# Score products on half of the array's rows, and a time-mixing stage with wide readings

**Trace summary.** The page is one execution under the profiler, slowest core; times in us unless marked ns, Lnnn a source line. Parts: engine busy times, 40 slices in busy tenths (PEclk is TensorE's granted clock), DMA queues, the critical chain, the costliest instruction groups (busy, mean ns, idle before and its releaser), DMA issues.

```text
span 2244.1 us, 34039 instructions
## 1 busy us (share of the span) xinstructions
PE 1894.5 (84%) x11839; PEld 1063.5 (47%) x11839; DVE 1395.9 (62%) x2389; ACT 923.6 (41%) x1547; POOL 428.4 (19%) x216
## 2 busy tenths in 40 slices
PE   2189999999788442999999988999659999989998
PEld 2013333333345330233333346777428888867776
DVE  4488888882556683988888723111649999951112
ACT  1206666668220030266666763444312222224443
POOL 5100000000004150000000000000029999920000
PEclk9559999999887575699999998999879999979999
DMA  2220101000000002200000000000011111000000
GB/s 68 72 79 27 33 30 32 29 12 11 12 0 0 0 21 81 67 28 27 28 28 27 21 10 29 19 19 9 0 59 57 57 58 57 20 19 20 19 19 19
DMA packets 42257, 68.68 MB, mean 31 GB/s; under 512 B 7138, under 2 KB 19452, under 8 KB 42108
## 3 DMA queue, kind: packets, MB, share of 16 engines
q1 hardware_dynamic: 42108, 66.75, 9.4%
HBM read 43.50 MB, written 15.34 MB: 26 GB/s over the span
## 4 chain that ended last, share of the span: by engine, by line
PE 62%; DVE 15%; POOL 11%; issue 6%; DMA 3%; ACT 1%; SPq 1%; POOLq 0%; DVEq 0%; ACTq 0%; PEldq 0%
PE ps L606 11%; PE ps L1218 10%; POOL ssm_inj L1346 10%; PE ps L595 10%; PE ps L581 10%; PE ps L1210 10%; DVE attn_mx L469 4%; PE ps L1006 2%; DMA attn_KX<-attn_KS 2%; DVE attn_ln_xn_tm L97 1%; ACT attn_prob L388 1%; DVE rwkv_state L896 1%; PE ps L951 1%; PE ps L555 1%; SPq L1619 1%
## 5 line engine op out<-in xcount | busy, mean ns | idle before, releaser
L469 DVE TENSOR_REDUCE attn_mx<-ps 128x1 f32<-128x512 f32 x1056 | 664.3, 683 | 162.1 <-PE ps L581 161.2
L388 ACT ACTIVATE attn_prob<-ps 128x686 f32<-128x686 f32 x768 | 529.7, 740 | 385.6 <-PE ps L595 382.5
L581 PE MATMUL ps<-attn_KX,attn_QX 128*128 128x512 bf16 x1024 | 425.0, 418 | 79.6 <-DMA attn_KX<-attn_KS 77.4
L595 PE MATMUL ps<-attn_QX,attn_KX 128*128 128x343 bf16 x1536 | 345.6, 313 | 9.0 <-issue 6.0
L1346 POOL TENSOR_TENSOR ssm_inj<-ssm_X,ssm_Br 128x1024 f32<-128x1024 f32 x128 | 300.7, 2394 | 68.0 <-DMA ssm_Br<-ssm_BD 68.0
L1431 DVE TENSOR_TENSOR_SCAN ssm_hst<-ps,ssm_inj 128x1024 f32<-128x1024 f32 x128 | 293.1, 2290 | 22.7 <-POOL ssm_inj L1346 15.3
L1180 DVE SCALAR_TENSOR_TENSOR x<-ps,moe_gate_e,x 128x128 f32<-128x128 f32 x256 | 72.3, 344 | 374.8 <-PE ps L1218 374.6
L606 PE MATMUL ps<-attn_prob,attn_VX 128*32 128x343 f32 x3072 | 300.9, 464 | 1.3 <-ACT attn_prob L388 1.0
L1125 ACT ACTIVATE moe_hid<-ps,moe_b 128x512 f32<-128x512 f32 x256 | 175.9, 687 | 236.2 <-PE ps L1210 236.2
L1507 PEld LDWEIGHTS ps<-ssm_w_z,ssm_hst 128*128 128x128 f32 x2048 | 237.5, 193 | 61.0 <-DVE ssm_hst L1431 33.3
L581 PEld LDWEIGHTS ps<-attn_KX,attn_QX 128*128 128x128 bf16 x1024 | 101.3, 99 | 340.7 <-DVE attn_mx L469 223.5
(11 more groups left out here) (294 smaller groups left out, 1224.5 us busy)
## 6 DMA issues: line engine op xcount, KB each, us to landing
ssm_Br<-ssm_BD SPq DMA_DIRECT2D x32, 512.0 KB, 4.9
attn_A<-attn_ast SPq DMA_DIRECT2D x16, 514.5 KB, 3.5
moe_W<-L_ffn_w SPq DMA_DIRECT2D x32, 256.0 KB, 3.1
attn_QX<-attn_QS SPq DMA_DIRECT2D x32, 218.6 KB
attn_KX<-attn_KS SPq DMA_DIRECT2D x32, 200.0 KB
attn_QS<-attn_qp SPq DMA_DIRECT2D x24, 264.0 KB, 3.4
attn_KS<-attn_kp SPq DMA_DIRECT2D x24, 256.0 KB, 3.7
w_skip<-L_attn_skip_proj SPq DMA_DIRECT2D x1, 1024.0 KB
```

The source lines that it names most:

```text
L388: nc.scalar.activation(prob[n % PR][:, :, :], ps[:, 2 * (n % 2):2 * (n % 2) + 2, 0:QC], ACT.Exp)\
L469: nc.vector.reduce_max(mx[:, k % 2, k // 2:k // 2 + 1], score[k % 3], AX_X).then_inc(score_free, 1)
L581: last = nc.tensor.matmul(score[k % 3], QX[slot][:, head, tile * P:(tile + 1) * P], KX[slot][:, head // 2, half * BANK:(half + 1) * BANK], ...
L595: last = nc.tensor.matmul(bank[2 * p + e][:, 0:QC], KX[slot][:, p, kt * P:(kt + 1) * P], QX[slot][:, 2 * p + e, c * QC:(c + 1) * QC], star ...
```

**Timings so far.**

| what | value |
|---|---|
| median of three runs | 2246.08 us (2245.2 to 2246.12) |
| the profiled execution | 2246.05 us, span 2244.1 us |
| mean granted clock of TensorE | 0.901 |
| TensorE, products | 1894.5 us busy, 84% |
| VectorE | 1395.9 us, 62% |
| ScalarE | 923.6 us, 41% |
| GpSimd | 428.4 us, 19% |
| chain of waits | TensorE 62%, VectorE 15%, GpSimd 11% |

**Computes.**

```python
x = x + 0.5 * attention(layernorm(x))      # 16 heads of 8, B = 2, T = 1024, C = 128
x = x + time_mixing(layernorm(x))
x = x + 0.5 * attention(layernorm(x))
x = x + 0.5 * experts(x); x = x + state_space(x); x = x + 0.5 * experts(x)

# attention: a softmax over the keys that a mask leaves, for each head
logits = einsum('bqhd,bkhd->bhqk', q * scale, k)
a = softmax(where(key_mask, logits, -inf)); out = einsum('bhqk,bkhd->bqhd', a, v)

# time mixing: r, k, v, g, w are projections of five mixed inputs
wdec = exp(-exp(w))
def step(S, inp):
    y = einsum('bhk,bhkj->bhj', r_t, S + u[None, :, :, None] * kv)   # kv = k_t outer v_t
    S = S * wdec_t[:, :, :, None] + kv
mu, var = mean and variance of y over the 8 lanes j of a head
yn = ((y - mu) / sqrt(var + EPS)) * gamma + beta
return yn * silu(g) @ W_o
```

**Change tried.** In attention each score and logit product takes the 64 partitions of its head's side, `side(head)`, instead of all 128, and the heads are visited in an order in which neighbouring products are on opposite sides. In time mixing all lanes' value weights are set up ahead; the products stay in PSUM, are multiplied by `k` in place and scanned from there, for each of the two sequences by itself; the sum over keys is a product with a 0/1 matrix `to_lane` that adds up in PSUM with channels on the partitions; the bonus comes from a product with the scaled same-head matrix; the normalisation goes through four pieces, with the mean taken off by a product with `centre`, the squares and the root on ScalarE.

```diff
+    def turn_of(k):
+        if k >= HALVES - 2:
+            return MC - 1, k % 2
+        m, half, e = k // 4, k // 2 % 2, k % 2
+        return (2 * (m // TPB) + e) * TPB + m % TPB, half
+    def side(head):
+        return slice(64 * (head % 2), 64 * (head % 2) + 64)
...
-                nc.vector.reduce_max(mx[:, k % 2, k // 2:k // 2 + 1], score[k % 3], AX_X).then_inc(score_free, 1)
+                nc.vector.reduce_max(mx[:, half, col:col + 1], score[k % 3], AX_X).then_inc(score_free, 1)
...
-                last = nc.tensor.matmul(score[k % 3], QX[slot][:, head, tile * P:(tile + 1) * P],
-                                        KX[slot][:, head // 2, half * BANK:(half + 1) * BANK], start=True, stop=True)
+                last = nc.tensor.matmul(score[k % 3], QX[slot][side(head), head, tile * P:(tile + 1) * P],
+                                        KX[slot][side(head), head // 2, half * BANK:(half + 1) * BANK], start=True, stop=True)
             last.then_inc(score_ready, 1)
+            return col // TPB % 2
...
-            for e in range(2):
-                last = nc.tensor.matmul(bank[2 * p + e][:, 0:QC], KX[slot][:, p, kt * P:(kt + 1) * P],
-                                        QX[slot][:, 2 * p + e, c * QC:(c + 1) * QC], start=True, stop=True)
+            for e in (first, 1 - first):
+                last = nc.tensor.matmul(bank[2 * p + e][:, 0:QC], KX[slot][side(e), p, kt * P:(kt + 1) * P],
+                                        QX[slot][side(e), 2 * p + e, c * QC:(c + 1) * QC], start=True, stop=True)
             last.then_inc(st_ready, 1)
+            return 1 - first
...
                 for p in range(2):
-                    pair(q, slot, i, p)
+                    at = pair(q, slot, i, p, 1 - at)
                     for j in beside[p:p + 1]:
-                        ahead(q, slot, it, j)
+                        at = ahead(q, slot, it, j)
```

The time-mixing stage, GpSimd and VectorE:

```diff
+        for b in range(B):
+            nc.gpsimd.tensor_tensor(rk[:, b, :], r_cm[:, b, :], k_cm[:, b, :], ALU.mult).then_inc(rk_ready, 1)
+        g.wait_ge(g_half, 1)
+        nc.gpsimd.tensor_tensor(mixed[0][:], mixed[0][:], xn[:], ALU.add).then_inc(mix_ready, 1)
+        for j in range(D):
+            for b in range(B):
+                if j >= 2:
+                    g.wait_ge(y_mm, B * (j - 2) + b + 1)
+                g.wait_ge(st_ready, B * j + b + 1)
+                nc.gpsimd.tensor_tensor(read[j % 2][:, b, :], state[j % 2][:, b, 0:T], r_cm[:, b, :], ALU.mult)\
+                    .then_inc(read_ready, 1)
...
-                nc.vector.tensor_scalar(wv_rep[u][:].rearrange("c (h k) -> c h k", k=D),
-                                        w["W_v"][:].rearrange("c (h j) -> c h j", j=D)[:, :, bass.ds(it * 2 + u, 1)]
-                                        .broadcast_to([P, H, D]), 1.0, None, ALU.mult).then_inc(rep_w, 1)
...
+        for j in range(D):
+            for b in range(B):
+                values = ps[:, 4 + 2 * b:6 + 2 * b, :].rearrange("p k n -> p (k n)")
+                v.wait_ge(v_mm, B * j + b + 1)
+                nc.vector.tensor_tensor(values, values, k_cm[:, b, :], ALU.mult).then_inc(kv_ready, 1)
+                v.wait_ge(kv_ready, B * j + b + 1)
+                if j >= 2:
+                    v.wait_ge(read_ready, B * (j - 2) + b + 1)
+                nc.vector.tensor_tensor_scan(state[j % 2][:, b, 1:T + 1], wd_cm[:, b, :], values, 0.0, ALU.mult, ALU.add)\
+                    .then_inc(st_ready, 1)
...
+        for t in range(NCH + 4):
+            for lag, stage in ((4, add), (3, gate), (2, normal), (1, variance), (0, total)):
+                if 0 <= t - lag < NCH:
+                    stage(t - lag)
+    ORDER = ("w", "k", "r", "v", "g")
```

and TensorE:

```diff
+        def values(j, b):
+            if j:
+                t_.wait_ge(st_ready, B * (j - 1) + b + 1)
+            for c in (2 * b, 2 * b + 1):
+                last = nc.tensor.matmul(bank[4 + c], wv_rep[:, j, :], part(xv, c), start=True, stop=True)
+            last.then_inc(v_mm, 1)
+        def readings(j, b):
+            t_.wait_ge(read_ready, B * j + b + 1)
+            if j == 0:
+                t_.wait_ge(bonus_out, 2 * b + 2)
+            for c in (2 * b, 2 * b + 1):
+                last = nc.tensor.matmul(bank[c], to_lane[:, j, :], part(read[j % 2], c), start=(j == 0), stop=(j == D - 1))
+            last.then_inc(y_mm, 1)
...
+            if m == "v":
+                t_.wait_ge(hs_ready, D + 2)
+                values(0, 0)
+        t_.wait_ge(proj_out, 5 * NCH)
+        values(0, 1)
...
+        for c in range(NCH):
+            t_.wait_ge(rk_ready, c // 2 + 1)
+            nc.tensor.matmul(bank[c], same_head_u[:], part(rk, c), start=True, stop=True).then_inc(bonus_mm, 1)
+        for j in range(D):
+            for b in range(B):
+                if j + 1 < D:
+                    values(j + 1, b)
+                readings(j, b)
...
+        for t in range(NCH + 3):
+            for lag, stage in ((3, project), (2, back), (0, centred)):
+                if 0 <= t - lag < NCH:
+                    stage(t - lag)
```

More of the change, by code:

```diff
@@ L576, in scores @@
                 for h in range(4):
-                    last = nc.tensor.matmul(score[k % 3][XQ * h:XQ * h + XQ, :], QX[slot][:, h, T:QW],
-                                            KX[slot][:, h // 2, half * BANK:(half + 1) * BANK], start=True, stop=True)
+                    last = nc.tensor.matmul(score[k % 3][XQ * h:XQ * h + XQ, :], QX[slot][side(h), h, T:QW],
+                                            KX[slot][side(h), h // 2, half * BANK:(half + 1) * BANK], start=True, stop=True)
             else:
                 head, tile = col // TPB, col % TPB
-                last = nc.tensor.matmul(score[k % 3], QX[slot][:, head, tile * P:(tile + 1) * P],
-                                        KX[slot][:, head // 2, half * BANK:(half + 1) * BANK], start=True, stop=True)
+                last = nc.tensor.matmul(score[k % 3], QX[slot][side(head), head, tile * P:(tile + 1) * P],
+                                        KX[slot][side(head), head // 2, half * BANK:(half + 1) * BANK], start=True, stop=True)
             last.then_inc(score_ready, 1)
+            return col // TPB % 2
         def turn(q):
@@ L750, in rwkv @@
     xv = sb(f"{tag}_xv", [P, B, T], F32)
-    head_sum = sb(f"{tag}_head_sum", [P, H], F32)
-    wv_rep = [sb(f"{tag}_wv_rep{i}", [P, C], F32) for i in range(2)]
-    bonus = sb(f"{tag}_bonus", [P, NT, H], F32)
+    same_head = sb(f"{tag}_same_head", [P, H, D], F32)
+    same_head_u = sb(f"{tag}_same_head_u", [P, C], F32)
+    centre = sb(f"{tag}_centre", [P, C], F32)
+    to_lane = sb(f"{tag}_to_lane", [P, D, C], F32)
+    wv_rep = sb(f"{tag}_wv_rep", [P, D, C], F32)
     stat = sb(f"{tag}_stat", [P, 4, NT * H], F32)
@@ L761, in rwkv @@
     env.rewind(m0)
-    v_tm, y, yn, yg = low[0], low[1], mixed[0], mixed[1]
-    tm = lambda t: t[:].rearrange("p b t -> p (b t)").rearrange("p (n h j) -> p n h j", h=H, j=D)
+    bonus, y, sq, yn, yg = low[0], low[1], xx, mixed[0], mixed[1]
     flat = lambda t: t[:].rearrange("p b t -> p (b t)")
+    part = lambda t, c: flat(t)[:, c * BANK:(c + 1) * BANK]
+    per_head = lambda ap: ap.rearrange("p (n h j) -> p (n h) j", h=H, j=D)
+    HPC = 4 * H
     s = lambda n: env.sem(f"{tag}_{n}")
@@ L792, in pool @@
-        ln.pool(g)
-        g.wait_ge(proj_out, 3 * NCH)
[L795 to L799, removed]
+        nc.gpsimd.affine_select(out=same_head[:], in_=same_head[:], compare_op=ALU.is_ge, fill=0.0, base=0,
+                                pattern=[[-D, H], [0, D]], channel_multiplier=1).then_inc(hs_step, 1)
@@ new lines, in pool @@
+        for j in range(D):
[5 more added lines that the diff above has]
+                    .then_inc(read_ready, 1)
+            if j == 2:
+                for c in range(NCH):
+                    g.wait_ge(bonus_out, c + 1)
+                    nc.gpsimd.tensor_tensor(part(bonus, c), part(bonus, c), part(v_cm, c), ALU.mult).then_inc(bonus_ready, 1)
@@ L825, in act, with turned, square, root @@
         a.wait_ge(decay_step, 1)
-        for dst in (k_cm, r_cm):
+        for dst in (k_cm, r_cm, v_cm):
             for c in range(NCH):
                 a.wait_ge(proj_mm, n + 1)
-                nc.scalar.activation(flat(dst)[:, c * BANK:(c + 1) * BANK], bank[4 + n % 2], ACT.Copy).then_inc(proj_out, 1)
+                nc.scalar.activation(part(dst, c), bank[6 + n % 2], ACT.Copy).then_inc(proj_out, 1)
                 n += 1
+        a.wait_ge(hs_step, 4)
+        nc.scalar.activation(same_head_u[:], same_head[:].rearrange("p h k -> p (h k)"), ACT.Copy, scale=cols[:, 9:10])\
+            .then_inc(scale_u, 1)
         for c in range(NCH):
             a.wait_ge(proj_mm, n + 1)
-            nc.scalar.activation(flat(g_cm)[:, c * BANK:(c + 1) * BANK], bank[4 + n % 2], ACT.Silu).then_inc(proj_out, 1)
+            nc.scalar.activation(part(g_cm, c), bank[6 + n % 2], ACT.Silu).then_inc(proj_out, 1)
             n += 1
         for c in range(NCH):
```

(165 more changed lines are left out.)

84 lines of the change are left out of this document (39 added, 45 removed).

**After the run.** Run time went down by 5.8%.

The changed kernel takes 2117.3 us (2114.37 to 2123.89, four runs) beside 2246.1 us before, a ratio of 0.9425 with a 95% interval of 0.9414 to 0.9436: 129 us less. The profiled execution took 2117.08 us, with a span of 2115.3 us.

A forecast was written before the change was run, and what follows sets the result against it. TensorE was taken to pace attention at 2.05 us a step, with VectorE's maxima taking over after the change; 60 us from attention plus 49 from time mixing, 109 us off 2246.1, gave 2137 us, range 2080 to 2195.

The forecast's parts named there:

- in attention where 60 were priced: Attention stages: 4 us saved in each of 14 groups and some 3 us in each of two last groups, about 60 us.
- time mixing where 49 were: Time-mixing stage: 21 us saved in the eight-lane loop, 20 in the tail and 8 in the front.
- the front: Time mixing before the lane loop: loses the bonus passes but gains a projection, 8 us saved.
- the loop of eight lanes: Time mixing: TensorE's products wait for VectorE's weight copy; without that wait 89 us become 68, 21 saved.
- the tail: Time mixing after the loop: 45 us of successive whole-tensor passes become a four-piece pipeline of about 25 us, 20 saved.
- The group of four heads: Attention inner loop: VectorE needs about 43 us a group against 49 now; 45 to 46 expected, since waits remain.
- The last group: Each of the two last groups in attention: some 3 us saved.
- Full overlap: Attention inner step: if neighbouring products overlap fully, the 1.3 us beside the sums become about 0.7.
- The forecast way to slower: Attention: halves do not overlap, 0.3 us shown in each of 336 steps, 100 us lost against 49 won, 2297 us; slower 0.07.
- The forecast of 8.5 us a lane: Time-mixing loop: VectorE needs 7.3 us a lane, TensorE 7.4, on two overlapping sequences; 8.5 a lane, 68 in all.

**What held the old time-mixing loop?.**

**The weight copies made ahead, in the kernel before.**

```diff
-                v.wait_ge(v_mm, it * 8 + (4 * u + 1))
-                nc.vector.tensor_scalar(wv_rep[u][:].rearrange("c (h k) -> c h k", k=D),
-                                        w["W_v"][:].rearrange("c (h j) -> c h j", j=D)[:, :, bass.ds(it * 2 + u, 1)]
-                                        .broadcast_to([P, H, D]), 1.0, None, ALU.mult).then_inc(rep_w, 1)
...
+        for j in range(D):
+            nc.vector.tensor_scalar(wv_rep[j][:].rearrange("c (h k) -> c h k", k=D),
+                                    w["W_v"][:].rearrange("c (h j) -> c h j", j=D)[:, :, j:j + 1]
+                                    .broadcast_to([P, H, D]), 1.0, None, ALU.mult).then_inc(rep_w, 1)
...
-            t_.wait_ge(rep_w, it * 2 + (u + 1))
+            t_.wait_ge(rep_w, D)
```

The loops are written out as well, and VectorE's products wait for the scan before. In the kernel before, the timeline shows the wait that this takes away, in brackets, and that the value products behind it, four in eight records, took from 3.70 to 6.70 us:

```profile
657.25 3.70 PE L1006 MATMUL ps<-rwkv_xv,rwkv_wv_rep 128*128 128x512 f32 x8 [1.16 <-DVE rwkv_wv_rep L886]
...
689.04 6.70 PE L1006 MATMUL ps<-rwkv_xv,rwkv_wv_rep 128*128 128x512 f32 x8 [2.10 <-DVE rwkv_wv_rep L886]
```

> The kernel before with one edit in time mixing: VectorE makes the eight copies of the value weight ahead of the loop instead of one in each lane, and the loop is written out. Theory: the old loop of 89 us was long because TensorE's value products waited each time for a copy that VectorE made only after the scan of the lane before, so that TensorE and VectorE took turns; with the copies ahead the products run beside the scan, a lane takes about 8 us instead of 11, and the kernel ends 20 to 25 us sooner, near 2223 us. Rival: the 32 narrow readings of 16 columns or GpSimd's product held the loop; then it stays within 5 us of 2246 us.

It took 2236.43 us (2235.45 to 2239.18), a ratio of 0.9958 with an interval of 0.9941 to 0.9974 to the kernel before: 8.5 us by the medians, between theory and rival. The chain of waits shows why; the wait for the copy is gone, and another round shows that was nearly as long:

```profile
687.13 4.48 DVE rwkv_state L898 x2
...
691.75 4.51 POOL rwkv_read L799
696.31 5.08 PE ps L1016 x32
701.38 5.55 PE ps L1008 x8
706.95 0.70 DVE rwkv_kv L894
707.68 4.49 DVE rwkv_state L898 x2
```

Scan, GpSimd's product, narrow readings, and behind them on TensorE the value products of the lane after next: 20.5 us from scan to scan. The loop went from 89.2 to 81.6 us (660.15 to 741.72).

Part of this round's length is the granted clock, 0.82 in this loop. The readings at 696.31 ran at 0.71 and the value products at 701.38 at 0.65. Narrow readings and value products of the same shape and number are shorter a little earlier, at 1.00:

```profile
686.20 3.64 PE L1016 MATMUL ps<-rwkv_head_sum,rwkv_read 128*128 128x16 f32 x32
...
689.69 3.68 PE L1008 MATMUL ps<-rwkv_xv,rwkv_wv_rep 128*128 128x512 f32 x8
```

The kernel before shows this too: the value products at 657.25 ran at 1.00 and those at 689.04 at 0.55. The eight sets of them that stand on its chain took 45.0 us; at 3.70 each they would be 29.6. So by this estimate some 15 of the old loop's 89 us were the lower clock.

**Wide readings on top of that.**

```diff
-            for t in range(NT):
-                at = (it * 2 + u) * H + t % 4 * P
-                last = nc.tensor.matmul(ps[:, t // 4, at:at + H],
-                                        flat(read[u])[:, t * P:(t + 1) * P], head_sum[:], start=True, stop=True)
+            for c in range(NCH):
+                last = nc.tensor.matmul(bank[c], w["W_o"][:], flat(read[u])[:, c * BANK:(c + 1) * BANK],
+                                        start=True, stop=True)
```

> The kernel before with the eight weight copies made ahead, and, in addition, each lane's 32 narrow readings of 16 columns (16 tiles, each in two records) replaced by four products of 512 columns, as wide as those of the changed kernel; their weights are not the lane's sums over keys, so what follows the loop works on other numbers. Theory: with the copies ahead the loop is still 81.6 us because a second round of waits is nearly as long: the scan 4.5 us, GpSimd's product 4.5, the narrow readings 5.1 to 7.0, the value products behind them 5.6, and the products with k 0.7, for two lanes. Wide readings and value products at 3.6 us each make that round 16.9 us, 8.4 a lane; the loop falls to about 68 us and the kernel takes about 2222 us (2216 to 2228). Rival: the readings' width is not what holds it, and only the handling of the two sequences one by one in the changed kernel shortens the loop; then the time stays at 2236 us.

It took 2230.32 us (2228.69 to 2233.03), a ratio of 0.9921 with an interval of 0.9905 to 0.9938: both edits together 17 to 18 us, the wide readings some 8 of them. The chain of waits in the loop:

```profile
707.92 5.38 DVE rwkv_state L898 x2
...
713.44 4.51 POOL rwkv_read L799
...
717.99 3.70 PE ps L1015 x8
721.69 3.45 PE ps L1008 x8
...
725.89 5.37 DVE rwkv_state L898 x2
```

The readings take 3.70 us instead of 5.08, the value products 3.45 instead of 5.55, and a round 18.0 us. The loop is 72.9 us (658.38 to 731.26), 9 us less, where 14 were expected. But it is not the width as such that makes the pieces shorter. At a granted clock of 1.00 the narrow readings took 3.64 us, no longer than the wide ones, and the value products are the same in both runs. What changed is the clock: 0.95 in this loop, and 1.00 in the round shown, where it was 0.82 with the narrow readings. Why TensorE is granted more with wide readings is not shown. The rest of the way to the changed kernel's loop was not isolated by a run.

**Why the prediction was right, and where its sizes were off.**

The forecast of 2137 us came out at 2117.3, with the direction and the places right: 74 us in attention where 60 were priced, 56 us in time mixing where 49 were, of which the front gave 16.5, the loop of eight lanes 22.9 and the tail 16.6. With all 128 rows back in attention the kernel still took 2188.8 us, 57 less than before, so the two parts stand by themselves.

**The main cause in attention.** The step was TensorE's, 2.05 us, and the change lets products on opposite halves of the array run together until VectorE's maxima set the step at 1.79 us. Three runs show it. With all 128 rows in each product again, and everything else as changed, the kernel took 2188.8 us and its step was 2.06 us. With all products on one half the step was 2.05 us where the granted clock was 1.00. With the maxima taken over half of the scores the changed kernel took 2021.1 us and a step 1.57 us: VectorE is what holds it now.

**The group of four heads, mis-sized.** The forecast put a group at 45 to 46 us and 4 us saved, leaving room for waits around VectorE's 43. By ScalarE's copies of each group's first sums, most groups take 44.1 to 44.4 us after and 49.7 to 50.0 before; over seven groups of the first stage it is 315.0 against 349.3 us, 4.9 us each. VectorE's waits are shorter than allowed for. The last group was put at 3 us saved; over the two thirds that lie between its first copy and its last it saved 1.2 (26.9 and 25.7 us). There the chain after the change passes through ScalarE's exponentials, which the change leaves as they are.

**Full overlap.** The forecast had the 1.3 us of products beside the sums become 0.7. With VectorE's load taken away they took 0.86 us. It did not matter, because VectorE needs more.

**The forecast way to slower.** It took the halves not to overlap and each step to show 0.3 us of weight loading and switching. The timeline has the products of the two halves starting 10 ns apart, and the step fell.

**The time-mixing loop.** 21 us were priced, from 89 to 68; it is 66.4 us. The sum was right, but partly by luck, since its reason was only part of the cause. The forecast named TensorE's wait for VectorE's weight copy. Making the copies ahead in the kernel before brought 8.5 us. A second round, from scan over GpSimd's product and the narrow readings to the value products queued behind them on TensorE, was 20.5 us for two lanes and held the loop at 81.6 us. Wide readings on top (a lane's readings in four products of 512 columns, not in narrow ones of 16) brought another 8 us and a loop of 72.9. They did it by the clock: at 1.00 the narrow ones took 3.64 us and the wide ones 3.70. The clock is a term that the forecast left out: it took the length of TensorE's products, "3.71 us and longer", as given.

The granted clock of the loop was 0.77 before, 0.82 with the copies ahead, 0.95 with wide readings on top and 1.00 in the changed kernel. A lane's value products took 3.70 us at 1.00 and 6.70 at 0.55, and by an estimate from their eight sets (45.0 us, against 29.6 at 3.70 each) some 15 of the old loop's 89 us were the lower clock.

The forecast of 8.5 us a lane was too long for most lanes, which take 6.9 with the two sequences in turn. On the other side, the first two of sixteen sequences take 14.8 us beside the gate's projection and the bonus products, and VectorE once stands still for 3.1 us while GpSimd multiplies the bonus; the forecast had no place for either. That the treatment of the two sequences in turn gives the rest is argued from the chain, not shown by a run.

**Front and tail.** 8 us were priced for the front and about 16 came: the lane loop's first products start before the gate's projection, which the forecast did not count; the loop's slow first sequences give some of it back. The tail was put at 20 us and saved 16.6: five small steps on VectorE for the inverse root, about 1.5 us, now recur for each of the four pieces, and a table load of 1.28 us of ScalarE, which lay hidden long before the root in the kernel before, stands on the chain.

**What to carry to other kernels.**

Where a contraction fills only half of the array's rows and the operands already lie on opposite halves of the partitions, taking just those rows and letting both halves be in flight shortens TensorE's work; price the gain by the engine that is next, here VectorE at 0.60 us for each maximum. In a loop that several engines pass round, removing one wait shows the next round of nearly the same length; price the rounds, each with TensorE's order of issue, before crediting one wait. Read the granted clock beside the length of TensorE's pieces before crediting an edit with making them shorter. A stretch in which the chain leaves an engine is not the time that the engine stands still: here the chain was away from VectorE for 13.5 us and VectorE idle for 3.1. An engine given spare work inside a loop, as GpSimd the bonus, should get it where no other engine waits for its next piece.

**What the runs showed of the hardware.**

A TensorE that is busy all the time was not always granted its full clock. With all score and logit products on the lower half of the array it was busy 100 of 100 us at a granted clock of 0.50, the lower of its two levels, 1.2 of 2.4 GHz, and in the same run there were stretches at 1.00; its four executions spread from 2515.5 us at a mean of 0.78 to 2630.4 us at 0.74. The changed kernel, whose products use both halves in turn, was granted 1.00 in the stretch from 1050 to 1100 us with TensorE busy 46.64 of 50 us. With the old visiting order on the halves the clock was 0.80 in one 50 us stretch of the loop. In the old time-mixing loop a lane's four products of 512 columns took 3.70 us at 1.00 and 6.70 us at 0.55; with the weight copies made ahead, a lane's narrow readings took 3.64 us at 1.00, 5.08 at 0.71 and 7.01 at 0.50, and the loop's granted clock rose from 0.82 to 0.95 when four wide products took their place. Times of such kernels should be read with the granted clock of the stretch beside them.

A score product and a logit product on opposite halves of the array started 10 ns apart. With 128 rows, and with both on the lower half, the logit product started some 0.22 us behind the score product (500.84 and 501.06 us; 353.71 and 353.94).
